# A scan stage whose expert choice and step-size sums move to other states

### What is the reference?

```python
dt_low, B, C = split(xT @ W_x.T)                # 64, 16 and 16 columns
delta = softplus(dt_low @ W_dt.T + b_dt)        # the step size, 256 channels
def step(h, inp):                               # over 512 tokens, 16 states a channel
    h = h * exp(delta_t * A) + delta_t * B_t * x_t
    return h, einsum('bdn,bn->bd', h, C_t)
y = (scan(step) + D_param * xT) * silu(z)
x = x + y @ W_out.T
# the block after it: layernorm, gate logits, softmax, the two best experts of 8
w, idx = top_k(softmax(xn @ gate_w), 2)
```

### What was edited?

The choice of experts (`dve_2b`) no longer begins behind state 13 of the sequence after, but behind state 0 of the one after that; the operations around it (`dve_2a`, `dve_0`, `dve_2c`, the places and logits on TensorE) move by one to four states. `later` enters a part without issuing its first operation, and the step behind the second product takes only the two newest parts. The step size's operations on ScalarE and GpSimd stand one to two states earlier, the second sum writes `v` instead of `rest`. Behind the last sum GpSimd waits for `ux` before it makes product 13, and its indirect DMAs stand behind the products of states 0 to 5. Three waits of TensorE change with it. Hunks that change one wait or one position on TensorE alone are left out below, but for `mix`.

```diff
@@ -118,12 +118,15 @@
             self.parts.remove(part)
             straight(part)
 
+    def later(self, part):
+        self.parts.append(part)
+
     def under(self, part):
         for _ in part:
             self.step()
 
-    def step(self):
-        for part in list(self.parts):
+    def step(self, newest=None):
+        for part in self.parts[-newest:] if newest else list(self.parts):
             if next(part, self) is self:
                 self.parts.remove(part)
 
@@ -1495,7 +1498,7 @@
                     if dt == 1:
                         pe.wait_ge(G.taken, min(s + 2, BATCH))
                         at_least(pe, added, s - 1)
-                        at_least(pe, R.counted, s - 2)
+                        at_least(pe, R.counted, s - 3)
                     nc.tensor.matmul(out[:, :], mixer[:, 0, :], pre[:, dt, :], start=True, stop=False)
                     nc.tensor.matmul(out[:, :], mixer[:, 1, :], pre[:, DT + dt, :], start=False, stop=True).then_inc(mixes, 1)
 
@@ -1590,21 +1595,19 @@
                         out(s - 1)
                     if n == 3 and after:
                         conv(s + 1, 3, psA[:, :])
-                    if n == 4 and older:
-                        places(s - 2)
                     if n in (4, 5) and after:
                         conv_z(s + 1, n - 4, psA[:, :])
                     if n == 7 and after:
                         mix(s + 1)
                     if n == 8 and after:
-                        project(s + 1, 1 - b)
+                        steps(s + 1, 0)
+                    if n == (8 if after else 6) and older:
+                        places(s - 2)
                     if n == 9 and after:
-                        steps(s + 1, 0)
-                    if n == (10 if after else 8) and before:
-                        logits(s - 1)
-                    if n == 10 and after:
                         steps(s + 1, 1)
                     if n == (11 if after else 9) and before:
+                        logits(s - 1)
+                    if n == (13 if after else 10) and before:
                         R.pe_1b(nc, pe, s - 1, 1 - b)
                     if n == 12 and later:
                         flip(s + 2)
@@ -1727,6 +1730,9 @@
                 b = s % 2
                 before, after, later, older = there(s - 1), there(s + 1), there(s + 2), there(s - 2)
                 for n in range(NB):
+                    if n == 10 and after:
+                        size(s + 1, 1)
+                        soften(s + 1)
                     if n + 3 < NB:
                         decay(s, b, n + 3)
                     elif after:
@@ -1749,23 +1755,21 @@
                         to_xc(s + 1, 1 - b)
                     if n == 8 and after:
                         to_low(s + 1)
+                    if n == 9 and after:
+                        size(s + 1, 0)
                     if n == (9 if after else 7) and before:
                         R.act_rows(nc, act, s - 1, 1 - b, (s - 1) // 2)
                     if n == 10 and after:
-                        size(s + 1, 0)
-                    if n == (10 if after else 8) and before:
+                        lengthen(s + 1)
+                    if n == (11 if after else 9) and before:
                         R.act_1(nc, act, s - 1, 1 - b)
-                    if n == 10 and after:
-                        size(s + 1, 1)
-                        soften(s + 1)
-                    if n == (12 if after else 10) and before:
-                        R.act_2(nc, act, s - 1)
-                    if n == 12 and after:
-                        lengthen(s + 1)
                     if n == 12 and later:
                         to_hT(s + 2)
+                    if n == 13 and later:
                         empty(s + 2, 0, psA[:, :])
-                    if n == 13 and later:
+                    if n == (14 if after else 11) and before:
+                        R.act_2(nc, act, s - 1)
+                    if n == 15 and later:
                         empty(s + 2, 1, psR[:, :])
             R.act_back(nc, act, LAST - 1)
             R.norm.act_root(nc, act, LAST)
@@ -1783,12 +1787,12 @@
 
             def lengthen(s):
                 pool.wait_ge(l_ready, s + 1)
+                pool.wait_ge(v_ready, s + 1)
                 pool.wait_ge(rest_ready, s + 1)
-                nc.gpsimd.tensor_tensor(rest[:, :, :], absv, rest[:, :, :], ALU.add).then_inc(sized, 1)
+                nc.gpsimd.tensor_tensor(v[:, :, :], absv, v[:, :, :], ALU.add).then_inc(sized, 1)
 
             def sum_up(s, b):
                 pool.wait_ge(sized, s + 1)
-                pool.wait_ge(v_ready, s + 1)
                 nc.gpsimd.tensor_tensor(delta[:, b, :, :], rest[:, :, :], v[:, :, :], ALU.add).then_inc(delta_ready, 1)
 
             R.pool_start(pool)
@@ -1802,18 +1806,22 @@
                     pool.wait_ge(dBx_done, s * NB + n + 2)
                     at_least(pool, y_summed, s * NB + n - RP + 1)
                     nc.gpsimd.tensor_tensor(HC[:, n % RP, :, :], H[:, n % RH, :, :], BC[:, n // CHUNK % SLOTS, 1, n % CHUNK:n % CHUNK + 1, :].to_broadcast([P, DT, SEQ]), ALU.mult).then_inc(hc_ready, 1)
-                    if n < 4 and there(s - 3):
-                        R.pool_one(pool, s - 3, 1 - b, n + 4)
-                    if 7 <= n < 11 and there(s - 2):
-                        R.pool_one(pool, s - 2, b, n - 7)
-                    if n >= 11 and not after:
-                        R.pool_one(pool, s - 2, b, n - 7)
+                    if after and there(s - 3):
+                        for i in ((0, 1), (2,), (3, 4), (5,), (6,), (7,))[n] if n < 6 else ():
+                            R.pool_one(pool, s - 3, 1 - b, i)
+                    if n < 4 and not after:
+                        for i in (2 * n, 2 * n + 1):
+                            R.pool_one(pool, s - 3, 1 - b, i)
+                    if n >= 8 and not after:
+                        R.pool_one(pool, s - 2, b, n - 8)
+                    if n == 10 and after:
+                        correct(s + 1)
                     if n == 11 and after:
-                        correct(s + 1)
+                        lengthen(s + 1)
                     if n == 12 and after:
-                        lengthen(s + 1)
-                    if n == 13 and after:
                         sum_up(s + 1, 1 - b)
+                        pool.wait_ge(ux_ready, s + 2)
+            R.pool_one(pool, LAST - 2, 1, 7)
             R.pool(pool, LAST - 1, 0)
             R.pool(pool, LAST, 1)
 
@@ -1868,7 +1876,7 @@
                     small.step()
                 at_least(dve, h_ready, m)
                 nc.vector.tensor_tensor(psX[:, 1, :], ux[:, 1, :], BC[:, c % SLOTS, 0, n % CHUNK, :], ALU.mult).then_inc(dBx_done, 1)
-                small.step()
+                small.step(newest=2)
                 if s == LAST and n > 3:
                     small.step()
                 dve.wait_ge(dBx_half, m + 1)
@@ -1901,16 +1909,18 @@
                     if n == 3 and before:
                         add(s - 1)
                         small.begin(R.norm.dve_stats(nc, chain, s - 1))
+                    if n == 0 and older:
+                        small.begin(R.dve_2b(nc, dve, chain, s - 2, b))
                     if n == 4 and later:
-                        small.begin(normalize(s + 2))
-                    if n == 5 and older:
-                        small.begin(R.dve_2c(nc, dve, chain, s - 2, b))
-                    if n == (7 if after else 5) and before:
-                        small.begin(R.dve_0(nc, dve, chain, s - 1, 1 - b, (s - 1) // 2))
-                    if n == (12 if after else 10) and before:
-                        small.begin(R.dve_2a(nc, dve, chain, s - 1, 1 - b))
-                    if n == (13 if after else 11) and before:
-                        small.begin(R.dve_2b(nc, dve, chain, s - 1, 1 - b))
+                        small.later(normalize(s + 2))
+                    if n == (6 if after else 5) and before:
+                        small.later(R.dve_0(nc, dve, chain, s - 1, 1 - b, (s - 1) // 2))
+                    if n == (9 if after else 7) and older:
+                        small.later(R.dve_2c(nc, dve, chain, s - 2, b))
+                    if n == (14 if after else 11) and before:
+                        small.later(R.dve_2a(nc, dve, chain, s - 1, 1 - b))
+                    if n == 12 and before and not after:
+                        small.later(R.dve_2b(nc, dve, chain, s - 1, 1 - b))
                     if n == 15 and after:
                         weigh(s + 1, 1 - b)
             close()
```

More of the change, by code:

```diff
@@ L1471, in conv @@
                 if g >= 2 and s > 0:
-                    pe.wait_ge(emptied, s * 4 + g if g == 3 else s * 4 + 1)
+                    pe.wait_ge(emptied, s * 4 + g)
                 for t in range(TAPS):
@@ L1544, in logits @@
                 pe.wait_ge(mixed, min(s + 3, BATCH) * DT)
-                at_least(pe, R.rowed, s)
```

(3 more changed lines are left out.)

### Where does the old version spend its time?

One profiled execution on the slowest core, in us unless ns is written; L12 is line 12 of the kernel. 1 busy time (PEld: TensorE's weight loads), 2 busy tenths in 40 slices (PEclk: granted clock), 3 DMA queues, 4 the chain that ended last, 5 costly groups with the idle time before them and its releaser, 6 DMA issues. The chain is left out here.

```text
span 3029.5 us, 47558 instructions
## 1 busy us (share of the span) xinstructions
PE 2394.5 (79%) x12596; PEld 1682.5 (56%) x12596; DVE 2048.4 (68%) x5988; ACT 1573.5 (52%) x3085; POOL 1748.7 (58%) x1361
## 2 busy tenths in 40 slices
PE   4229995886599873299979888888889888759993
PEld 4229994665499842299933333333334433339993
DVE  6504445775444465155529999999999999964555
ACT  3115554774255453155546666666666667515551
POOL 5745551356455447555516677777777777754552
PEclk9999998997799975599989999999999999879997
DMA  9237773211587642377733344444444444327777
GB/s 302 88 108 232 229 225 95 64 51 43 155 229 228 203 129 80 106 228 230 226 104 133 133 137 130 148 142 140 136 130 141 134 134 135 132 66 230 232 229 246
DMA packets 265951, 474.58 MB, mean 157 GB/s; under 512 B 36291, under 2 KB 179479, under 8 KB 265680
## 3 DMA queue, kind: packets, MB, share of 16 engines
q1 hardware_dynamic: 223552, 400.63, 44.2%
q0 software_dynamic: 33664, 67.98, 6.3%
q10 hardware_dynamic: 8592, 4.33, 0.5%
HBM read 378.44 MB, written 96.18 MB: 157 GB/s over the span
## 5 line engine op out<-in xcount | busy, mean ns | idle before, releaser
L1804 POOL TENSOR_TENSOR ssm_HC<-ssm_H,ssm_BC 128x1024 f32<-128x1024 f32 x255 | 600.1, 2353 | 262.0 <-DVE ssm_psX L1870 124.0
L1539 PE MATMUL ssm_psY<-ssm_HC,ident 128*128 128x512 f32 x1020 | 508.8, 623 | 106.7 <-POOL ssm_HC L1804 104.9
L1699 ACT ACTIVATE ssm_dA<-ssm_delta,A 128x511 f32<-128x511 f32 x512 | 332.8, 710 | 151.7 <-DVE ssm_H L1879 129.1
L1539 PEld LDWEIGHTS ssm_psY<-ssm_HC,ident 128*128 128x128 f32 x1020 | 186.6, 193 | 373.0 <-issue 188.8
L1877 DVE TENSOR_TENSOR_SCAN ssm_H<-ssm_dA,ssm_psX 128x512 f32<-128x512 f32 x256 | 309.3, 1208 | 0.0
L1879 DVE TENSOR_TENSOR_SCAN ssm_H<-ssm_dA,ssm_psX 128x512 f32<-128x512 f32 x256 | 304.9, 1191 | 0.0
L473 POOL DMA_INDIRECT xslots<-att_r_xn,att_r_idx x128 | 130.0, 1016 | 178.3 <-DVE att_r_idx L453 140.1
L918 POOL DMA_INDIRECT a_back<-a_yr,a_to_row x135 | 131.1, 971 | 146.2 <-DVE a_yr L999 126.1
L918 POOL DMA_INDIRECT b_back<-b_yr,b_to_row x135 | 131.1, 971 | 145.5 <-DVE b_yr L999 125.4
L918 POOL DMA_INDIRECT d_back<-d_yr,d_to_row x135 | 131.1, 971 | 140.2 <-DVE d_yr L999 120.0
L918 POOL DMA_INDIRECT c_back<-c_yr,c_to_row x135 | 131.1, 971 | 139.2 <-DVE c_yr L999 119.0
(11 more groups left out here) (608 smaller groups left out, 5793.5 us busy)
## 6 DMA issues: line engine op xcount, KB each, us to landing
ssm_BC<-bc_rows SPq DMA_DIRECT2D x128, 1024.0 KB
a_W<-in_l_pack SPq DMA_DIRECT2D x71, 514.0 KB
b_W<-in_l_pack SPq DMA_DIRECT2D x71, 514.0 KB
c_W<-in_l_pack SPq DMA_DIRECT2D x71, 514.0 KB
d_W<-in_l_pack SPq DMA_DIRECT2D x71, 514.0 KB
a_xs<-xslots SPq DMA_DIRECT2D x64, 131.0 KB
b_xs<-xslots SPq DMA_DIRECT2D x64, 131.0 KB
c_xs<-xslots SPq DMA_DIRECT2D x64, 131.0 KB
```

The costliest lines, as they stand in the source:

```text
L1539: last = nc.tensor.matmul(psY[:, dt, :], k.ident[:, :], HC[:, n % RP, dt, :], start=(n == 0), stop=(n == NB - 1))
L1699: last = nc.scalar.activation(dA[:, n % RA, dt, 1:], delta[:, b, dt, 1:], ACT.Exp, scale=A[:, dt, n:n + 1])
L1804: nc.gpsimd.tensor_tensor(HC[:, n % RP, :, :], H[:, n % RH, :, :], BC[:, n // CHUNK % SLOTS, 1, n % CHUNK:n % CHUNK + 1, :].to_broadcast([ ...
```

### How fast was the old version?

| what | value |
|---|---|
| median of three runs | 3028.49 us (3024.49 to 3032.68) |
| profiled execution | 3031.39 us, span 3029.5 us |
| VectorE busy in the span | 2048.4 us (68%) |
| TensorE busy in the span | 2394.5 us (79%) |
| GpSimd busy, of it `HC` products | 1748.7 us (58%), 255 products of 2353 ns |
| 1560 to 2640 us, mean busy of 120 us | TensorE 104.62, VectorE 116.31, ScalarE 78.69, GpSimd 87.87 |
| one state without small operations | 3.42 us (2106.58 to 2110.00) |

### What happened to the run time?

The kernel now needs 0.6% more time.

The changed kernel takes 3047.66 us (median of 10 runs, 3042.27 to 3051.03) against 3029.39 us before (10 runs): 1.006 times the time, 95% interval 1.005 to 1.007. It is 18 us slower, where 28 us less were forecast.

A forecast was written before the change was run, and what follows sets the result against it. VectorE was taken to bound the scan stage, busy 116.3 of every 120 us. Stalls freed, 3.9 us, less about 2.1 of new holds, give 1.8 to 2 us a sequence, 14 times: 27 us, so 3001 us, range 2980 to 3022.

The forecast's parts named there:

- the choice's stalls would go, about 3.9 us a sequence: On VectorE, choice operations reading SBUF twice stop waiting for GpSimd at states 11 to 14; frees 58 us in all.
- two of the choice's operations would be held 0.7 and 1.6 us in state 1: On VectorE, the choice's second and third operation meet GpSimd's back-to-back products 13 to 15; about 2.1 us a sequence lost.
- forecast 9.4: VectorE's gate product moves from 7.3 us to about 9.4 us behind delta*u.
- also covers TensorE's sums of product 15: With product 15 made until 7.1 us behind delta*u, the gate at about 9.4 leaves time for TensorE's sums of it.
- the forecast gain of about 2 us a sequence: Net in the scan stage: 3.9 us freed less about 2.1 held, 1.8 to 2 us a sequence, 14 times.
- The rival named as the strongest way to slower: In the scan stage, held choice and late products cost a microsecond a sequence net: 3042 us; chance of slower 0.08.
- Its last part: TensorE, idle until product 13 arrives, delays gate and gather; no separate size given.
- Its first part: The choice's operation on VectorE is held through both GpSimd products, as once before, and GpSimd stays behind; no separate size.

### Why was the prediction wrong?

**The main cause.** In the changed kernel GpSimd makes product 13 only when delta*u is done; TensorE, whose instructions stand in one order, idles 2.56 us for it, and its queue has a convolution and the sums of products 14 and 15 behind the sum of product 13. The gate product therefore waits for TensorE, 46.6 us in the stage. With GpSimd's wait taken out the kernel took 3017.85 us, with the convolution put ahead of the sum of product 13 it took 3022.06, both less than the kernel before (3030.85 beside them, 3029.39 beside the changed kernel); the changed kernel takes 3047.66.

**That the choice's stalls would go, about 3.9 us a sequence: right.** The choice's operations that read SBUF twice no longer fall where GpSimd works without a gap. From the gate product to the next delta*u the time fell from 60.74 us in the mean to 56.80, 3.9 us.

**That two of the choice's operations would be held 0.7 and 1.6 us in state 1: right.** They took 0.65 and 1.78 us in place of 0.18, held 0.5 and 1.6 us. VectorE was ready for the gate 9.3 us behind the end of delta*u, forecast 9.4. The trace thus agrees with the Trainium skill, page "SBUF — State Buffer", section "Who interferes with whom", that a VectorE instruction with two SBUF inputs contends with a GpSimd instruction that reads SBUF. But these holds cost nothing in the end: with the choice one state later they vanished, and the gate's wait grew from 46.6 to 74.3 us.

**That the gate, forecast 9.4 us behind delta*u, "also covers TensorE's sums of product 15": this step failed.** It set the end of GpSimd's product 15, 7.1 us behind delta*u, against the gate, and left out what TensorE still had to do in order from product 13 on. From the start of that sum (2130.79 us) to the gate (2141.37) it is 10.6 us: 3.1 for the sum, 3.9 for the convolution, 3.6 for the other two sums. The gate came 13.1 us behind the end of delta*u, or 11.4 where the clock held. At full clock that alone eats up the forecast gain of about 2 us a sequence: with the clock kept full a sequence took 69.40 us, and 69.24 in the mean before.

**The clock was in no term of the sum.** Behind TensorE's idle stretch the granted clock was 0.59, a mix of 1.2 and 2.4 GHz, and the gate came 1.7 us later in 9 of 13 sequences. The trace of before had shown such a fall: a sum behind 2.20 us of idle time took 3.03 us in place of 1.98, where nothing waited for it. With matmuls of no use in both idle stretches the clock stayed at 1.00 and the kernel took 3034.49 us, 13 less. The Trainium skill, page "TensorE: Matmul & The Clock Gate", section "What's actually happening", says that the throttled state is the default and that activity releases it. The trace agrees: the granted clock was 0.59 behind the idle stretch and 1.00 where the stretches were filled. With the stretch ahead of product 13 alone filled, the kernel took 3047.85 us, as the clock then fell at the gap ahead of product 12 in 7 of 13 sequences and the added matmuls had taken the idle time that would have covered it.

**The rival named as the strongest way to slower, 3042 us, came within 6 us of the time, in part by luck.** Its last part was right: TensorE, idle until product 13 arrives, delays the gate. Its first part, the choice held through two GpSimd operations and GpSimd left behind, did not happen: no operation of the choice was held more than 1.6 us, and GpSimd made its next product only at 2146.45 us, when VectorE had brought what it needs. It also said of such a hold "as once before", but in the kernel before the choice's operation took 3.3 us in 11 of 15 sequences. Slower had a chance of 0.08, far too low: TensorE's delay had been followed through its queue neither in the forecast nor in the rival, whose loss of a microsecond a sequence was worked out from no row (the trace has 1.3 in the mean).

### What carries over to other kernels?

A wait that spares one engine a collision can delay everything queued behind the awaited result on every consumer: follow each consumer's queue, in its order and with its durations, up to the next join, not the one producer's end time alone. Where a consumer must idle, put work that doesn't need the late result ahead of it (here one convolution, 26 us), and reckon with the clock that TensorE can lose behind idle time. Operations of VectorE that read SBUF twice belong where GpSimd stands still. But a stall under another engine's longer wait costs nothing, so remove the longer one first. The same wait put into the kernel before cost 20 us by the other way: there VectorE reached the gate last, and an operation of the choice, held 1.66 us by a delayed product, was the price.

### What did the runs show of the hardware?

- TensorE's clock fell behind short idle stretches, though not each time. In the changed kernel, of 13 sequences, it fell behind 1.56 and 1.54 us of idle time ahead of the sum of product 12 in 2; of the other 11 it fell behind 2.56 us ahead of product 13 in 9 and stayed full in 2. With GpSimd's wait taken out it fell behind the 1.54 us in 12 of 13, with the convolution moved in 11 of 13 (sums of 3.68 and 3.42 us behind it in place of 1.98). With only the stretch ahead of product 13 filled, it fell at the one ahead of product 12 in 7 of 13; with both filled it stayed full.
- A two-input operation of VectorE does not always get in between two GpSimd operations that follow each other at once. Before, one of the choice was held past the start of the next GpSimd operation (2118.64 us) and took 3.32 us, in 11 of the 15 sequences about as long. In the changed kernel the choice's third operation was held 1.6 us and ended, at 2135.40 us, when the third product of an unbroken run of four ended (2128.38 and three of 2.32 make 2135.34). Why it got in there and not before stays open.
